# The response of a state-space layer made by matmuls in the attention stage, and its Toeplitz blocks kept as interleaved channel pairs

### What does this kernel compute?

```python
# layer 1, sequence mixer; INNER = 256 channels, D_STATE = 64 states each
h = layernorm(x); u, v, g = split(h @ in_w + in_b, 3)
u = silu(depthwise_conv(u, conv_w, conv_b))       # 3 taps
eA = exp(-exp(A_log))                             # (256, 64)
def step(s, ut):
    s = s * eA + ut[..., None] * B_p
    return s, sum(s * C_p, -1) + ut * D_p
y = scan(step, 0, u)                              # over the 512 tokens
y = y * sigmoid(g) + silu(v)
s = x + y @ out_w + out_b
```

### Which lines change?

The response is made in the attention stage. A window of 64 slots treats 32 channels as 16 pairs, two channels of 64 states on the 128 partitions: POOL multiplies the 128 distances with the rates in four pieces of 128 x 512 (kx), ScalarE takes their exponentials, and TensorE sums over the states in 32 matmuls with a nearly empty weight matrix of 8 columns a pair (cbz), of which each matmul takes four, into a shared PSUM bank. VectorE copies 256 columns to kst with the two channels of a pair interleaved, adds D_p, and SyncE stores four pieces of it to k_dram. In the gated stage POOL's, ScalarE's and VectorE's work on kexp is gone. The Toeplitz block of a group comes in pieces of 256 elements (128 distances of two channels), and the matmul reads one channel of it with a step of two elements. U is stored with the channels innermost, so the gated stage writes it contiguously and the scan's copy to Ug reads it with a step. The decays of the first two groups are made in the gated stage, the taps of the convolution 16 slots earlier, and the waits ahead of the scan's first loads are fewer. Buffers are placed anew. The diff, cut to its core:

```diff
+KPW = INNER // 2 // B
+KQ = KPW // NC
+KR = 2 * KQ
...
+        kx = sb("kx", [P, KPW, P])
+        kx_flat = kx[:, :, :].rearrange("p j t -> p (j t)")
+        cw_b = kx_flat[:, 0:TAPS * INNER].rearrange("p (j i) -> p j i", i=INNER)
+        bias_rows = kx_flat[0:TAPS + 1, 3 * INNER:4 * INNER]
+        inb3 = kx_flat[0:TAPS, 4 * INNER:5 * INNER]
+        valid = kx_flat[0:TAPS + 1, 5 * INNER:5 * INNER + 3 * P].rearrange("p (j i) -> p j i", i=P)
+        w_s2 = kx_flat[:, 5 * INNER + 3 * P:5 * INNER + 5 * P].rearrange("p (j i) -> p j i", i=P)
+        cbz = sb("cbz", [P, INNER // 2, KR])
+        kst = sb("kst", [P, KPAD, 2])
+        kst_flat = kst[:, :, :].rearrange("p k c -> p (k c)")
+        pos0 = sb("pos0", [P, P])
+        d_k = sb("d_k", [P, B, 2])
+        zeros = sb("zeros", [P, P])
...
-        U = sb("U", [P, INNER, TILES])
+        U = sb("U", [P, TILES, INNER])
...
+        Tt = [sb(f"Tt{n}", [P, CP, P, 2]) for n in range(2)]
+        eab = sb("eab", [P, CG * NST])
...
-        k_dram = nc.dram_tensor("k_scratch", (INNER, KPAD), F32).ap()
+        k_dram = nc.dram_tensor("k_scratch", (INNER // 2, KPAD, 2), F32).ap()
...
+                if 0 <= k - 1 < B and l == 33:
+                    w = k - 1
+                    sp.wait_ge(kst_step, w + 1)
+                    for g in range(NC):
+                        i0 = KPW * w + KQ * g
+                        sp.dma_start(k_dram[i0:i0 + KQ, :, :], kst[BLK * g:BLK * g + KQ, :, :]).then_inc(k_stored, 16)
...
-            sp.wait_ge(krow_ready, 2)
-            sp.dma_start(k_dram.rearrange("(h p) k -> p h k", p=P), krow[:, :, :]).then_inc(k_stored, 16)
-
-            sp.wait_ge(k_stored, 16)
+            sp.wait_ge(k_stored, 16 * NC * B)
+            sp.wait_ge(ea_stored, 16)
 
             def toeplitz(g, p, first):
                 if not first:
                     sp.wait_ge(t_used, g - 1)
-                k0 = k_dram[bass.ds(CG * g, CG), 0:P]
-                sp.dma_start(Tt[p][:, :, :], bass.AP(k0.tensor, k0.offset, [[1, P], [KPAD, CG], [1, P]]))\
+                k0 = k_dram[bass.ds(CP * g, CP), 0:P, :]
+                sp.dma_start(Tt[p][:, :, :, :].rearrange("p i t c -> p i (t c)"),
+                             bass.AP(k0.tensor, k0.offset, [[2, P], [2 * KPAD, CP], [1, 2 * P]]))\
                     .then_inc(t_loaded[p], 16)
...
             toeplitz(0, 0, True)
-            sp.wait_ge(ea_stored, 16)
-            sp.wait_ge(sv_done, TILES)
-            sp.wait_ge(u_done, TILES)
-            sp.wait_ge(sig_ready, 3 * TILES)
-            sp.wait_ge(vg_psum, TILES)
             decay_rates(0)
             toeplitz(1, 1, True)
             decay_rates(1)
...
+            def response_arguments(w, j):
+                if j == 0:
+                    if w == 0:
+                        pool.wait_ge(ms_filled, filled("taps", 1))
+                    else:
+                        pool.wait_ge(ms_filled, filled("K", w - 1))
+                a = KPW * w + KQ * j
+                pool.tensor_tensor(kx[:, KQ * j:KQ * j + KQ, :], pos0[:, None, :].to_broadcast([P, KQ, P]),
+                                   nea_pair[:, a:a + KQ][:, :, None].to_broadcast([P, KQ, P]),
+                                   ALU.mult).then_inc(kx_arg, 1)
...
+                if now and l in (56, 58, 60, 62):
+                    response_arguments(k, (56, 58, 60, 62).index(l))
...
-            def distances(b, m, first):
-
-                if not first:
-                    pool.wait_ge(kred_done, b - 1)
-                    settle(pool)
-                pool.tensor_tensor(kexp[m][:, :, :, :], pos0[:, None, None, :].to_broadcast([P, 2, KB, P]),
-                                   hold_ab[0][:, :, bass.ds(KB * b, KB)][:, :, :, None].to_broadcast([P, 2, KB, P]),
-                                   ALU.mult).then_inc(karg_ready, 1)
-
-            def weigh(b, m):
-
-                pool.wait_ge(kexp_ready, b + 1)
-                settle(pool)
-                pool.tensor_tensor(kexp[m][:, :, :, :], kexp[m][:, :, :, :],
-                                   hold_ab[1][:, :, bass.ds(KB * b, KB)][:, :, :, None].to_broadcast([P, 2, KB, P]),
-                                   ALU.mult).then_inc(kweighed, 1)
-                pool.wait_ge(kweighed, b + 1)
-                settle(pool)
-                pool.tensor_tensor(kexp[m][:, :, 0:KB // 2, :], kexp[m][:, :, 0:KB // 2, :],
-                                   kexp[m][:, :, KB // 2:KB, :], ALU.add).then_inc(kmul_ready, 1)
             for m in range(2):
                 norm_rows(m, m, True)
-            pool.wait_ge(poolB, N_POOLB)
-            pool.wait_ge(ea_ready, 1)
-            pool.wait_ge(cb_ready, 1)
-            pool.wait_ge(lgt_psum, B)
-            distances(0, 0, True)
-            distances(1, 1, True)
-            weigh(0, 0)
-            for b in range(2):
-                norm_rows(b + 2, b, False)
-                weigh(b + 1, 1 - b)
-                distances(b + 2, b, False)
-            with pool.Fori(1, B // 2 - 1) as b2:
+            with pool.Fori(1, B // 2) as b2:
                 for m in range(2):
-                    b = 2 * b2 + m
-                    norm_rows(b + 2, m, False)
-                    weigh(b + 1, 1 - m)
-                    distances(b + 2, m, False)
-            weigh(B - 1, 1)
+                    norm_rows(2 * b2 + m, m, False)
...
+                if was and l == 31:
+                    w = k - 1
+                    pe.wait_ge(ms_emptied, filled("K", w) - 1)
+                    pe.wait_ge(kx_exp, NC * w + NC)
+                    if w == 0:
+                        pe.wait_ge(cbz_ready, 2 * KQ)
+                    for q in range(KQ):
+                        for g in range(NC):
+                            j = KQ * g + q
+                            for h in range(2):
+                                mm = pe.matmul(MS[BLK * g:BLK * g + KQ, P * h:P * h + P],
+                                               cbz[:, KPW * w + j, KQ * h:KQ * h + KQ], kx[:, j, :],
+                                               start=(q == 0 and h == 0), stop=(q == KQ - 1 and h == 1),
+                                               skip_group_check=True)
+                    mm.then_inc(ms_filled, 1)
...
                 for i in range(CG):
                     r, k = TILES * (i % NC), i // NC
-                    mm = pe.matmul(YT[p][r:r + TILES, P * k:P * k + P], Ug[p][:, i, :], Tt[p][:, i, :],
+                    mm = pe.matmul(YT[p][r:r + TILES, P * k:P * k + P], Ug[p][:, i, :], Tt[p][:, i // 2, :, i % 2],
                                    start=(k == 0), stop=False, skip_group_check=True)
...
+                if was and l in (0, 2, 4, 6):
+                    j = l // 2
+                    act.wait_ge(kx_arg, NC * (k - 1) + j + 1)
+                    x = kx[:, KQ * j:KQ * j + KQ, :]
+                    act.activation(x, x, ACT.Exp).then_inc(kx_exp, 1)
...
-            def decays(b, m):
-
-                act.wait_ge(karg_ready, b + 1)
-                act.activation(kexp[m][:, :, :, :].rearrange("p h n t -> p (h n t)"),
-                               kexp[m][:, :, :, :].rearrange("p h n t -> p (h n t)"), ACT.Exp,
-                               scale=-1.0).then_inc(kexp_ready, 1)
...
-                if more:
-                    decays(b + 2, m)
...
+                    act.wait_ge(lgt_psum, B)
+                    act.wait_ge(xn1_kept, B)
+                    tile_decay(0, 0, True)
+                    tile_decay(1, 1, True)
...
+                if G == 20:
+                    dve.wait_ge(pool1, N_POOL1)
+                    of = cb_pair[:, :].rearrange("p (n q) -> p n q", q=KQ)
+                    to = cbz[:, :, :].rearrange("p (n q) r -> p n q r", q=KQ)
+                    for q in range(KQ):
+                        for h in range(2):
+                            r = slice(HALF * h, HALF * h + HALF)
+                            dve.tensor_copy(to[r, :, q, KQ * h + q], of[r, :, q]).then_inc(cbz_ready, 1)
+                if was and l == 32:
+                    w = k - 1
+                    dve.wait_ge(ms_filled, filled("K", w))
+                    if w == 0:
+                        dve.wait_ge(kst_zero, 1)
+                    wait(dve, k_stored, 16 * NC * w)
+                    dve.tensor_copy(kst[:, P - 1:2 * P - 1, :].rearrange("p k c -> p c k"),
+                                    MS[:, 0:2 * P].rearrange("p (c k) -> p c k", c=2)).then_inc(ms_emptied, 1)
+                    dve.wait_ge(ms_emptied, filled("K", w))
+                    dve.tensor_tensor(kst[:, P - 1, :], kst[:, P - 1, :], d_k[:, w, :], ALU.add).then_inc(kst_step, 1)
...
-            def respond(b, m):
-
-                dve.wait_ge(kmul_ready, b + 1)
-                wait(dve, kadd_done, b)
-                dve.tensor_reduce(kpart[:, :, :], kexp[m][:, :, 0:KB // 2, :].rearrange("p h n t -> p h t n"), AX.X,
-                                  ALU.add).then_inc(kred_done, 1)
-                dve.wait_ge(kred_done, b + 1)
```

(88 more changed lines are left out.)

28 lines of the change are left out of this document (5 added, 23 removed).

### What did one profiled run look like?

One profiled execution on the slowest core, in us unless ns is written; L12 is line 12 of the kernel. 1 busy time (PEld: TensorE's weight loads), 2 busy tenths in 40 slices (PEclk: granted clock), 3 DMA queues, 4 the chain that ended last, 5 costly groups with the idle time before them and its releaser, 6 DMA issues.

```text
span 1067.9 us, 18356 instructions
## 1 busy us (share of the span) xinstructions
PE 815.6 (76%) x6570; PEld 420.1 (39%) x6570; DVE 682.8 (64%) x1263; ACT 549.5 (51%) x1067; POOL 542.0 (51%) x621
## 2 busy tenths in 40 slices
PE   0248998889898988998889974875477576889890
PEld 0113333333333332333333321853354355767680
DVE  6647656756866768677677732488899654434338
ACT  1212646646665656556566574253457444566452
POOL 1737647639558486594765300483475760212223
PEclk9998889989999999999999995586798867999995
DMA  7583954946838658487395100000000587887232
GB/s 199 111 195 129 189 127 146 200 108 147 199 118 183 171 142 197 100 190 189 124 205 130 51 1 10 1 1 0 1 0 0 156 228 182 233 240 218 82 94 79
DMA packets 125676, 135.44 MB, mean 127 GB/s; under 512 B 23177, under 2 KB 111138, under 8 KB 123938
## 3 DMA queue, kind: packets, MB, share of 16 engines
q1 hardware_dynamic: 114082, 96.45, 38.4%
q10 hardware_dynamic: 9472, 33.82, 10.0%
q0 software_dynamic: 2048, 4.21, 1.1%
HBM read 97.79 MB, written 36.27 MB: 126 GB/s over the span
## 4 chain that ended last, share of the span: by engine, by line
PE 40%; DVE 25%; issue 12%; POOL 11%; DMA 7%; ACT 3%; SPq 1%; DVEq 0%; ACTq 0%; POOLq 0%
PE AV L935 8%; PE MX L900 8%; DVE nmax L1595 7%; DMA Tt<-k_scratch 4%; PE FF L925 4%; POOL xs_scratch L847 3%; POOL xg L712 3%; DVE U L1828 2%; PE MX L1184 2%; DVE OT L1601 2%; POOL qs L669 2%; PE MX L1246 1%; DVE KT L1554 1%; PE MB L944 1%; PE MA L1176 1%
## 5 line engine op out<-in xcount | busy, mean ns | idle before, releaser
L1595 DVE TENSOR_REDUCE nmax<-MX 128x1 f32<-128x512 f32 x512 | 333.1, 682 | 171.1 <-PE MX L900 169.6
L1309 ACT ACTIVATE E<-EX 128x512 f32<-128x512 f32 x512 | 293.7, 598 | 194.4 <-PE EX L911 190.1
L900 PE MATMUL MX<-KT,QT 48*128 48x512 bf16 x512 | 195.1, 419 | 58.0 <-DVE nmax L1595 37.0
L911 PE MATMUL EX<-QT,KT 51*128 51x512 bf16 x512 | 195.1, 418 | 6.3 <-ACT E L1309 6.0
L712 POOL TENSOR_TENSOR xg<-xg,xnT 128x512 f32<-128x512 f32 x128 | 163.1, 1289 | 19.8 <-DMA xg<-gate_scratch 19.8
L900 PEld LDWEIGHTS MX<-KT,QT 48*128 48x128 bf16 x512 | 63.9, 145 | 217.8 <-DVE nmax L1595 161.6
L925 PE MATMUL FF<-xg,w_r 64*128 64x512 f32 x256 | 137.2, 616 | 11.4 <-POOL xg L712 11.4
L935 PE MATMUL AV<-E,vp 128*32 128x512 f32 x1024 | 140.7, 622 | 0.7 <-ACT E L1309 0.7
L926 PE MATMUL MA<-xg,w_r 64*128 64x512 f32 x256 | 137.9, 619 | 0.0
L863 POOL DMA_INDIRECT moe_scratch<-route_buf,row_to x32 | 31.1, 972 | 109.8 <-DVE route_buf L1898 102.5
L1083 PE MATMUL MX<-w_cv,hR 128*128 128x256 f32 x192 | 56.9, 440 | 38.6 <-DVE vgb L1824 38.6
(11 more groups left out here) (285 smaller groups left out, 1451.6 us busy)
## 6 DMA issues: line engine op xcount, KB each, us to landing
xg<-gate_scratch ACTq DMA_DIRECT2D x64, 512.0 KB, 4.3
Tt<-k_scratch SPq DMA_DIRECT2D x16, 1024.0 KB, 8.3
qk_scratch<-parts SPq DMA_DIRECT2D x32, 384.0 KB, 6.5
QT<-qk_scratch SPq DMA_DIRECT2D x16, 768.0 KB, 8.7
KT<-qk_scratch SPq DMA_DIRECT2D x16, 768.0 KB, 11.0
qk_scratch<-parts SPq DMA_DIRECT2D x32, 256.0 KB, 6.5
eab<-ea_scratch SPq DMA_DIRECT2D x16, 512.0 KB, 5.0
qk_scratch<-parts SPq DMA_DIRECT2D x32, 128.0 KB, 6.9
```

Of the source, the lines that this page charges most:

```text
L900: pe.matmul(MX[n % 2][:, :], fixed(QT, 0, NROW, t, h, c), moving(KT, 0, NROW, t, h), start=True, stop=True).then_inc(mx_psum, 1)
L911: pe.matmul(EX[n % 2][:, :], fixed(KT, HALF, AROW, t, h, c), moving(QT, HALF, AROW, t, h), start=True, stop=True).then_inc(ex_psum, 1)
L1309: act.activation(E[:, a % 2, h, :], EX[n % 2][:, :], ACT.Exp, scale=float(HD) ** -0.5).then_inc(e_ready, 1)
L1595: dve.tensor_reduce(nmax[t % 2][:, :, :].rearrange("p h c -> p (h c)")[:, u:u + 1], MX[G % 2][:, :], AX.X, ALU.max, negate=True).then_inc( ...
```

### What were the times without the change?

| | |
|---|---|
| runs | 1066.55 us median, 1065.09 to 1074.03 |
| profiled execution | 1070.1 us, span 1067.9 us |
| busy over the span | PE 815.6, VectorE 682.8, ScalarE 549.5, POOL 542.0 us |
| DMA | 135.44 MB, 125676 packets, 111138 of them under 2 KB |
| chain that ended last | PE 40%, VectorE 25%, issue 12%, POOL 11%, DMA 7% (Tt from k_scratch alone 4%) |

### What was predicted before the run?

The prediction took TensorE to bound the attention stage, VectorE the gated stage, and TensorE with the DMA engines the scan. It summed 1066.5 - 40 - 35 - 3 + 38 = 1026.5 us and predicted 1027 us, range 995 to 1058.

### What happened to the run time?

The edit saved 4.6% of the run time.

The changed kernel takes 1020.07 us (median of four runs, 1015.97 to 1021.42) against 1068.12 us: a ratio of 0.9537, 95% interval 0.9485 to 0.9589. The profiled execution took 1018.97 us, its span is 1017.2 us. Ratios and their intervals are taken from the fast runs, so they differ a little from the quotient of the medians (0.9550 here). The prediction was 1027 us with a range of 995 to 1058.

The account below looks back on a forecast made before the run.

Parts of the forecast that it names:

- the sum: Whole kernel: 1066.5 - 40 - 35 - 3 + 38 = 1026.5 us.
- The gated stage, 40 us saved because TensorE then sets the pace: Gated stage: with VectorE relieved, TensorE sets the pace at 0.71 of 140 us, saving about 40 us.
- 26 us of VectorE's time from the contiguous store of U beside an idle POOL: Gated stage: the 1216 ns strided store should take some 400 ns, 26 us less in 32 tiles.
- 35 us from scatters that no longer follow the stage, and from a scan that starts without waiting for them: Behind the gated stage: scatters move beside the last batches; some 35 of 45 us before their landing go.
- 3 us from Toeplitz blocks in larger pieces: Scan: larger pieces relieve the DMA engines; with TensorE busy 0.88 there, 3 us are counted.
- might run at half speed: Scan: TensorE reads stepped blocks at half speed, 21.8 us more; part of the 1105 us case, slower by over 1% 0.07.
- 38 us for the response in the attention stage: Attention stage: charge for 256 added fp32 matmuls, with 32 POOL products and 32 exponentials fitting mostly into free time.
- to overlap by two: Attention stage: response matmuls, paired within one column group, overlap by two as an estimate, costing 27 to 40 us of TensorE.
- a record of 323 ns: Attention stage: fp32 matmuls of 128 columns were taken at 323 ns each.
- the scan's 21.8 us: Scan: 512 fp32 matmuls of 128 columns were taken to cost 21.8 us of busy time, four column groups at once.
- the forecast 78 for the first two: Gated stage and what follows: savings of 40, 35 and 3 us, entered as 78 in the slower case.

### Why was the prediction right, and where its steps were off?

The kernel became faster by 48 us in 1068; the sum had forecast 40. The total was right in part by luck, as its terms were off by up to 20 us and in different directions. The main cause is that POOL's large products left the stage in which TensorE makes u, v and g and VectorE gates them. That stage fell from 146.0 to 89.3 us. With POOL's products alone taken out of the kernel before, and all of the rest of the response still in it, the stage fell to 100.3 us and the kernel to a ratio of 0.9516, as much as the whole change brought (0.9537). VectorE's operations with two operands in SBUF had waited there for POOL's running operation, in ten of the 32 stores of U for 1 to 3 us. Everything of the response taken out gave 89.9 us for the stage. What the change gained beyond that, about 25 us in the stage and behind it, paid for the 24 us that it cost in the attention stage.

Point by point, with what was forecast:

- *The gated stage, 40 us saved because TensorE then sets the pace.* The mechanism is right: afterwards TensorE is busy 40.00 of 40 us in the second half of the stage, and 80.7 of 91 over all of it. The size was too small: 56.7 us were saved. The stage was taken as 140 us and was 146.0, and the saving was scaled from one stretch in its second half, past the tiles into which the router is woven. In 725 to 775 us of the kernel before TensorE was busy only 26.19 of 50, at a granted clock of 0.73.
- *26 us of VectorE's time from the contiguous store of U beside an idle POOL.* They came (25.5 us, 1216 to 417 ns), but mostly not through the layout: with the step put back alone the store took 604 ns, the stage 89.8 us and the kernel 1019.11 us. So the layout was 6 us of VectorE's time and nothing of the kernel's, and the other 19.5 us were waits behind POOL's operations.
- *35 us from scatters that no longer follow the stage, and from a scan that starts without waiting for them.* This step failed in its reason and in half its size. From the last tile to the end 17.8 us were gained. The forecast took a store of U at 814.38 us for the start of the last batch, and 830 us for its end; that store is the 22nd of 32, and the last one begins at 844.6. The scatters of the kernel before did not wait for it; they began 15.5 us ahead of it. With POOL's products alone left out they began 15.9 us ahead, and the rest of the kernel took 219.6 us against 223.3. The kernel before without any response started its last scatter 3.4 us after the last tile, and its scan still reached its steady pace (the first load of a block on the chain of waits) 60.2 us after that tile (848.9 - 788.7), against 65.1 before (909.7 - 844.6) and 49.0 after (860.7 - 811.7). Read so, about 5 us are the scatters and 11 are decays and blocks that are now loaded, with the exponentials of those decays taken, ahead of the last tile; no run changed these loads alone. Their gain was left out of the forecast as a term of its own. A full delay of the scatters does cost 27 us: the changed kernel with them held until the last tile took 1050.58 us, one with them left early on the same chip 1023.39.
- *3 us from Toeplitz blocks in larger pieces.* Nothing can be seen: with pieces of 512 B and a contiguous read put back the kernel took 1023.39 us, a ratio of 0.9506 against 0.9537, and a block landed 8.1 us after its issue either way. The stepped read of TensorE, which the forecast feared might run at half speed, costs nothing that shows either (19.2 us of busy time stepped, 20.1 contiguous).
- *38 us for the response in the attention stage.* It was 24.1 us. The step that was mis-sized is the overlap of the matmuls. They were taken to overlap by two, since two in a row go to one column group, for 27 to 40 us; they are busy for 16.2 us in all:

```profile
L982 PE MATMUL MB<-kx,cbz 128*4 128x128 f32 x512 | 16.2, 280 | 0.0
```

  A window's 64 records take 1.94 us, and 2.64 where the clock was low as they began: 30 to 41 ns a record, no more than in the scan, where column groups alternate (512 in 19 to 22 us). The forecast also took a record of 323 ns for one matmul, but both the 256 new ones and the scan's 256 show 512 records, two for each, so that the scan's 21.8 us were the price of 256 alike. Leaving out the whole work on the response took 13 to 17 us off the stage and 19 us off the kernel.
- About 9 us of those 24 were in no term of the sum: TensorE's granted clock fell at 636.5 us, early in the stage's tail, instead of at 643.8, late in it, and two periods of that tail took 17.35 us each instead of 11.63 and 13.24. From the end of the last maximum to the last transposes it was 36.2 us before, 47.0 after and 45.0 with the response left out, so the response itself is 2 us of it.

The errors cancelled in part. The gated stage gave 56.7 us for a forecast of 40, what follows it 17.8 for 38 (the scatters and the larger pieces), and the attention stage cost 24.1 for 38: together 50.7 us of the profiled span for a forecast of 40. That 74.5 us came close to the forecast 78 for the first two is luck, as one of them was 17 us too small and the other 20 too large.

### What carries over to other kernels?

When the mean time of one operation is twice its median, look at its longest cases beside the other engines before blaming its layout: here a store with a step of 32 elements cost 0.6 us by itself and 1.2 us in company. Work on POOL with operands in SBUF is not free beside a VectorE that multiplies SBUF by SBUF, even where POOL is idle half of the time (20.39 us busy of 40 here); move it to a stage where VectorE reads PSUM. And a store, scatter or load that seems to follow a stage should be placed by its own first start, not by the chain: in this kernel, as far as the traces tell, the early loads of two groups were worth about 11 us and the scatters about 5.

### What did the runs show of the hardware?

The attention stage suits POOL's products because VectorE there mostly reduces scores from PSUM: the maxima took 682 ns before and 682 ns after, with 33.0 us of new products on POOL.

The fall of TensorE's clock in the tail of the attention stage was not expected. In that tail only the exponentials and the products with the values are left, and TensorE leaves gaps. The granted clock was 1.00 in 622 to 643 us of the kernel before and 0.50, the level of 1.2 GHz, in 644 to 650; in the changed kernel it was 0.51 in 636.6 to 671. In the kernel before and in the two kernels made from it the first products at the lower level came 20 to 23 us after the end of the last maximum; in the changed kernel and the four made from it they came 3 to 7 us after it, in the one without any response too. At the lower level eight products with the values took 1.93 us instead of 1.07 and a round of the tail 4.26 instead of 2.98 us. Eight of the nine rounds ran at this level in the changed kernel and two before, so that six rounds more cost about 8 us. The granted clock came back to 1.00 (671 to 674 us) once the last window's matmuls of the response had run, and the last eight products took 1.07 us again; without the response they took 1.94. Why the fall comes earlier in all five is open: no experiment separated the placement of buffers, the order of the last slots or the remaining small work in them. Making the response is ruled out as the cause, since the clock fell early without it.
